# An output step's results ahead of the next pair's masks and exponentials, in the order of VectorE and ScalarE

## The edit

On VectorE the step's results of step p-1 now come ahead of `masks(p + 1)`, in every iteration. On ScalarE they come ahead of `expo(p + 1)`, except where s is 2 or 5 (the squares and the reciprocal root of the layernorm), which stay behind it. Operations, tiles, semaphores and TensorE's order are the same.

```diff
@@ local_scalar
             for p in range(NP + 9):
+                if has_step(p - 1) and (p - 1) % 8 not in (2, 5):
+                    step(p - 1)
                 if p + 1 < NP:
                     expo(p + 1)
-                if has_step(p - 1):
+                if has_step(p - 1) and (p - 1) % 8 in (2, 5):
                     step(p - 1)
@@ local_vector
             for p in range(NP + 9):
                 w, s = p // 8, p % 8
+                if has_step(p - 1):
+                    step(p - 1)
                 if p + 1 < NP:
                     masks(p + 1)
-                if has_step(p - 1):
-                    step(p - 1)
                 if 1 <= w <= 8 and s == 4:
```

## The computation

```python
# attention of one layer: local windows of 256, plus 64 pooled latents
Q, K, V = x @ wq, x @ wk, x @ wv                      # 16 heads of 64
p = softmax(where(mask, Qb @ Kw.T / 8, -inf))          # a block of 256 queries, 512 keys
local = p @ Vw
rem = (softmax(where(lmask, GQ @ GK.T / 8, -inf)) @ GV) @ r_out_w
gl, gr = sigmoid(Q . gate_local_w), sigmoid(Q . gate_remote_w)
x1 = layernorm(x + (gl * local + gr * rem) @ w_out)
# then: router with top 2 of 8 experts, the experts' FFN, and a second layernorm
out = layernorm(x1 + ffn(x1))
```

## Where the time went without the edit

| | |
|---|---|
| median of 3 runs | 2223.54 us |
| profiled execution | 2227.83 us |
| its span, slowest core (7) | 2225.9 us |
| TensorE matmul busy | 1790.0 us, 80% |
| VectorE busy | 608.3 us, 27% |
| ScalarE busy | 527.1 us, 24% |
| mean granted TensorE clock, core 7 | 0.864 |

### One profiled run, no edit

One profiled execution on the slowest core, in us unless ns is written; L12 is line 12 of the kernel. 1 busy time (PEld: TensorE's weight loads), 2 busy tenths in 40 slices (PEclk: granted clock), 3 DMA queues, 4 the chain that ended last, 5 costly groups with the idle time before them and its releaser, 6 DMA issues.

```text
span 2225.9 us, 30246 instructions; the slowest of 8 cores (2174.6 to 2225.9 us)
## 1 busy us (share of the span) xinstructions
PE 1790.0 (80%) x10705; PEld 950.6 (43%) x10705; DVE 608.3 (27%) x1562; ACT 527.1 (24%) x1013; POOL 748.5 (34%) x751
## 2 busy tenths in 40 slices
PE   5899966666666650399999999999999999999910
PEld 3334423444434420265474564554545545455400
DVE  0122154343443435111312212223121222221122
ACT  1101263232233210041041130311402204022035
POOL 1110000001010103544456555665656656545210
PEclk9999966666676665699999999999999999999955
DMA  6643140113131111756699897888988889879256
GB/s 98 96 82 68 20 105 15 48 41 41 48 48 48 29 29 18 135 97 98 119 146 146 142 159 122 155 140 150 149 142 148 145 147 155 140 125 168 39 134 205
DMA packets 105472, 230.42 MB, mean 104 GB/s; under 512 B 47480, under 2 KB 48504, under 8 KB 103872
## 3 DMA queue, kind: packets, MB, share of 16 engines
q0 software_dynamic: 94752, 193.01, 52.9%
q1 hardware_dynamic: 10576, 35.48, 5.5%
HBM read 610.30 MB, written 43.45 MB: 294 GB/s over the span
## 4 chain that ended last, share of the span: by engine, by line
PE 74%; DMA 7%; issue 7%; DVE 5%; ACT 5%; another core or an unknown queue 2%; DVEq 0%; ACTq 0%; SPq 0%; POOL 0%; POOLq 0%
PE pb L1251 26%; PE pb L1276 25%; PE pb L666 4%; PE pb L365 4%; DMA x_st<-x_comb 3%; PE pb L686 2%; DMA out<-yb 2%; PE pb L353 2%; PE pb L329 2%; ACT Pt L720 2%; PE pb L655 2%; DMA x1s<-yb,toku 1%; PE pb L594 1%; DVE rgb L799 1%
## 5 line engine op out<-in xcount | busy, mean ns | idle before, releaser
L1251 PE MATMUL pb<-xT,ring 128*128 128x512 bf16 (+3 forms) x4096 | 583.6, 303 | 21.7 <-ACT hT L1291 14.5
L1276 PE MATMUL pb<-ring,hT 128*128 128x512 bf16 x2624 | 568.7, 379 | 5.7 <-issue 5.7
L1291 ACT ACTIVATE hT<-pb,b1t 128x512 bf16<-128x512 f32 (+3 forms) x512 | 254.5, 533 | 856.5 <-PE pb L1251 742.3
L1251 PEld LDWEIGHTS pb<-xT,ring 128*128 128x128 bf16 x4096 | 347.7, 98 | 253.1 <-issue 31.4
L1276 PEld LDWEIGHTS pb<-ring,hT 128*128 128x128 bf16 x2624 | 256.4, 98 | 314.7 <-issue 8.1
L1157 POOL DMA_INDIRECT ring<-w,widx x256 | 252.6, 987 | 377.5 <-PE pb L1276 148.9
L1341 DVE COPY ring<-ring 128x2048 bf16<-128x2048 bf16 x256 | 180.9, 725 | 476.8 <-DMA ring<-w,widx 466.9
L1166 POOL DMA_INDIRECT ring<-w,widx x256 | 265.9, 1038 | 89.0 <-issue 67.6
L865 POOL DMA_DIRECT2D x1b<-xr x16 | 8.8, 552 | 473.4 <-DVE xr L830 473.4
L720 ACT ACTIVATE Pt<-pb 128x512 bf16<-128x512 f32 x192 | 100.8, 597 | 259.6 <-PE pb L594 248.9
L1321 DVE TENSOR_SCALAR yb<-pb,ment 128x512 f32<-128x512 f32 x82 | 60.8, 750 | 187.6 <-PE pb L1276 167.0
(11 more groups left out here) (186 smaller groups left out, 1302.4 us busy)
## 6 DMA issues: line engine op xcount, KB each, us to landing
x_st<-x_comb POOLq DMA_DIRECT2D x34, 256.0 KB, 5.2
xr<-x_comb SPq DMA_DIRECT2D x16, 512.0 KB, 3.4
x1s<-xr SPq DMA_DIRECT2D x16, 512.0 KB, 2.7
ring<-w,widx POOLq DMA_INDIRECT x512
yb<-x1s SPq DMA_DIRECT2D x16, 512.0 KB, 4.3
out<-yb SPq DMA_DIRECT2D x16, 512.0 KB, 5.0
x1b<-xr POOLq DMA_DIRECT2D x16, 256.0 KB, 3.8
wA<-wk POOLq DMA_DIRECT2D x2, 1024.0 KB, 22.7
```

The costliest lines, as they stand in the source:

```text
L1251: ins = e.matmul(PB[bk][:, 0:n], ring[s][:, j * 2048 + kc * 256 + fi * 128: j * 2048 + kc * 256 + fi * 128 + 128], xt[:, kc * 768 + col:kc ...
L1276: ins = e.matmul(PB[bk][:, :], hT[:, ft * 768 + b * 128:ft * 768 + (b + 1) * 128], ring[b // XS[g]][:, j * 2048 + f4 * 512:j * 2048 + (f4 ...
L1291: e.activation(hT[:, ft * 768 + col:ft * 768 + col + n], PB[2 + 2 * s + ft % 2][:, 0:n], AF.Gelu, bias=b1t[g % 2][:, s * 32 + ft:s * 32 + ...
```

## Measured

Faster: a run takes 4.7% less time than it did.

With the change the kernel takes 2135.35 us on the median, 2115.79 us at the least; its time is 0.9527 of the kernel before (95% interval 0.9498 to 0.9557), about 105 us less of 2223.5. The profiled execution took 2120.32 us, with a span of 2118.3 us on its slowest core (core 3). Some executions of either kernel are slowed on one half of the chip's cores; the ratio leaves them out, the medians do not.

A forecast was written before the change was run, and what follows sets the result against it. It took the local attention stage to be bound by a chain between TensorE and the other two engines, no engine full. 2223.5 us less 131 of waits and 20 of clock gave 2072 us, range 2025 to 2112 us.

The forecast's parts named there:

- the chain: Local attention stage: bound by work going back and forth between TensorE and VectorE/ScalarE; late results cost TensorE 141.5 us.
- the count of the waits left: Local attention stage: 10 us of TensorE's 141.5 us of waits for results would stay, so 131 us less.
- faster by over 2%: Whole kernel: chance 0.93 of this outcome, beside 0.05 for within 2% and 0.02 for slower.
- masks and exponentials, made later, are not missed: Local attention stage: no work is added, and masks made later are wanted only one pair on.
- The strongest way to a loss: Local stage: TensorE waits for late masks instead, 32 times about a microsecond more, giving 2255 us; slower had chance 0.02.
- The gated sum: Step after the remote part's projection: 0 to 0.8 us of wait stays, 0.3 on the mean, 5 us over 16 steps.
- The other results: Remaining output steps of local attention: results of 0.6 to 1.5 us fit wholly under scores and values.
- the prediction had 2.2: After the remote part's projection: VectorE's two multiplications, sum and gap end about 2.2 us after it.
- the clock, put at 20 us: Local attention stage: fewer pauses keep the granted clock, 0.64 on the mean, high for longer; 20 us less.
- the sum: Local attention stage: 131 us of waits gone plus 20 us from the clock, giving 2072 us for the kernel.

## Looking back

### Why the prediction missed: the chain was right, the count of the waits left was not

**Right: what bounds the stage, and that it would be freed.** TensorE started each output step only when the previous step's results were out of PSUM, and these stood behind the next pair's exponentials and masks. With them ahead, TensorE's waits for results fell from 141.5 us on the slowest core before to 60.1 on the slowest core after, and the kernel's time fell by 4.7%, all of it in the local attention stage (107.3 of 107.6 us of span). The forecast of faster by over 2% held. VectorE's order is the main cause: alone it took 75.9 us off the stage on the mean of the cores (kernel ratio 0.9671), ScalarE's order alone 17.2 us (ratio 0.9937), both 121.9 us.

**Right: masks and exponentials, made later, are not missed.** The strongest way to a loss was that TensorE would wait for masks. It waited 0.7 us for one in the whole stage on the slowest core, and 2.2 us at the most on the others.

**Wrong: 10 us of waits left, 131 us gone. This is the step that failed.** On the slowest core 60.1 us of waits for results were left, so 81.4 us were gone and not 131. The 50 us too many are of three kinds. With the expert routing moved behind the stage, 42.5 us are left on core 0 (42.1 to 43.5 on the eight cores): so some 32.5 us are the results' own latency, counted too low. 8.1 us are a stall, told below. The other 9.5 us or so are the routing, which the count left out.

**The routing.** The count read one window without routing and carried it over all of them. Three of the stage's eight windows also hold a batch of expert routing, a chain of small VectorE operations of about 6.7 us between two results. The changed kernel's timeline on its slowest core in such a window (start, duration), VectorE:

```profile
439.91 0.16 DVE L906 TENSOR_REDUCE rt_m<-lg 128x4 f32<-128x16 f32 x1
...
445.62 0.96 DVE L949 TENSOR_TENSOR Mrun<-Mrun,Mb 128x8 bf16<-128x8 bf16 x4 [0.17 <-DVE Mb L945]
446.60 0.69 DVE L813 SCALAR_TENSOR_TENSOR xr<-xr,pb 128x512 f32<-128x512 f32 x1
...
447.21 0.68 DVE L815 SCALAR_TENSOR_TENSOR xr<-xr,pb 128x512 f32<-128x512 f32 x1
```

and TensorE:

```profile
439.74 2.54 PE L666 MATMUL pb<-wo_t,combT 128*128 128x512 bf16 x11
...
443.23 0.53 PE L642 MATMUL pb<-Vt,Pt 128*128 128x65 bf16 x12
448.27 3.57 PE L655 MATMUL pb<-ro_s,GQT 128*128 128x512 bf16 x8 [4.51 <-DVE xr L815]
```

The output projection ended at 442.3 us, but VectorE was in the routing until 446.6, so its result came at 447.9 and TensorE waited 4.51 us. The kernel before has the same routing in the same place; its slack hid it, as the wait ahead of this projection was 20.3 us with the routing in the stage and without it. With the routing moved out, the stage shortened by 4.5 us in the old order and by 29.8 in the new one, on the mean of the cores. These 25.3 us between the two are not VectorE's delay alone, as the stalls told below went with it. In cores 4 to 7, which had none, the new order's stage shortened by 18.3 us.

**The results' own latency.** The largest of the 42.5 us is the gated sum: 18.5 us in 16 steps, 1.2 us each, where 0.3 us were allowed. The other results, which were to fit wholly under scores and values, leave 24.0 us. TensorE's timeline in a window without routing, changed kernel, slowest core:

```profile
486.91 3.57 PE L655 MATMUL pb<-ro_s,GQT 128*128 128x512 bf16 x8
...
491.60 0.52 PE L642 MATMUL pb<-Vt,Pt 128*128 128x65 bf16 x12
493.07 0.61 PE L661 MATMUL pb<-ubf_s,comb 128*128 128x128 bf16 x8 [0.95 <-DVE comb L806]
```

From the end of the projection (490.5) to the first transpose are 2.6 us of VectorE's work and handing over, where the prediction had 2.2, and scores and values cover 1.6 of them. The granted clock there is 0.50 in the projection (486.9 to 490.5 us) and 0.96 in the scores and values right behind it (490.5 to 492.1 us).

**Wrong in size, the other way: the clock, put at 20 us.** The stage's granted clock went from 0.65 to 0.73 on the slowest core and to 0.77 on core 7, and the same 2181 matmuls took 39.8 us less there and 50.8 us less here (336.1 to 296.4 and to 285.3). That fewer pauses are enough to raise it, with the results in their old order, was shown by filling about 43 us of the pauses with idle matmuls: the clock went to 0.70 and the stage's own matmuls took 24.2 us less on core 7. The Trainium skill, "TensorE: Matmul & The Clock Gate", Part 1, says that the throttled state is the default and that activity releases it. The traces agree, at 0.65, 0.70 and 0.73 to 0.77 as pauses shrink.

The two errors partly cancel, and that is luck. Without routing in either kernel the reordering takes 147.2 us off the stage, close to the 151 us (131 and 20) of the sum. But on core 5 of these two kernels the waits for results fell by 93 us (136.3 to 43.1) and the matmuls took 54 us less (337.3 to 283.1).

**Not foreseen: stalls in half of the cores.** In the profiled execution cores 0 to 3 have two stalls each in the middle of a pair's scores, 3.7 to 9.5 us long, 10.9 to 18.5 us in all, and cores 4 to 7 none. In the one shown here, on the slowest core, TensorE, VectorE and ScalarE stood still together for about 9 us, while GpSimd went on with its writes for half of that time:

```profile
466.10 0.42 PE L606 MATMUL pb<-QT,KT 64*128 64x128 bf16 x2
...
470.22 0.98 POOL L1018 DMA_INDIRECT lists<-meta,rowi  x1 [0.27 <-issue]
...
475.04 0.60 ACT L733 ACTIVATE xtf<-pb 128x512 f32<-128x512 f32 x1 [9.32 <-remote]
475.06 0.69 DVE L825 COPY xtf<-pb 128x512 f32<-128x512 f32 x1 [9.74 <-remote]
475.23 0.37 PE L606 MATMUL pb<-QT,KT 64*128 64x128 bf16 x2 [8.71 <-remote]
```

Each of these cores has a third stall at the third batch of the routing. The profile puts it down as a wait ahead of a router matmul, 3.1, 4.7, 7.1 and 8.1 us long on cores 0 to 3, but the copy that TensorE waited for had itself stood still:

```profile
670.34 0.60 ACT L733 ACTIVATE xtf<-pb 128x512 f32<-128x512 f32 x1 [6.71 <-remote]
670.36 0.69 DVE L825 COPY xtf<-pb 128x512 f32<-128x512 f32 x1 [2.07 <-remote]
...
671.41 3.56 PE L686 MATMUL pb<-lrw_s,xtf 128*128 128x12 f32 x16 [8.08 <-DVE xtf L825]
```

So the slowest core lost 24.6 us to stalls, and the mean of the eight cores 10.0 us. All come while or just after GpSimd writes the routing's lists. The new order is not needed for them: with ScalarE's order alone changed cores 0 to 3 have them too (6.9 to 9.7 us in two, and a third), and the kernel before has shorter ones in cores 5 to 7 (two of about 2 us, and 4.2 us on core 7 at the third batch). With routing and writes moved out, none is left on any of the eight cores, and the two halves of the cores are level (342.4 and 345.0 us); this is one execution. Which of the two brings them, and why in these cores, was not tried and stays open: cores 4 to 7 do the same writes without a stall.

So the gain of the slowest core, 107 us, is 147 us of reordering, less 25 us that go with the routing, stalls included, less some 15 us by which the slowest core gains less than the mean. Its stalls, 24.6 us against 10.0 on the mean, are of the size of those 15.

### What to carry to other kernels

When an engine's queue is put in the order in which its results are waited for, read the waits of every kind of iteration, not of one: work that slack hid (here 6.7 us of small operations in three of eight windows, and 18 us of stage) shows up as a wait once the chain is tighter. After a pause is removed, count on more than its length where TensorE's granted clock is low for its pauses: here some 40 to 50 us of matmul time came on top of 68 to 91 us of waits. And price the next wait with the clock that its covering matmuls will get, and with the handing over between engines: here a result that was to cost 0.3 us a step cost 1.2 us.

### What the runs showed of the hardware

Idle matmuls, whose results nobody reads, raised the granted clock of a stage with pauses from 0.65 to 0.70 on core 7, and its own matmuls took 311.9 us for 336.1. The stage with 1168 matmuls more did not get longer: 488.0 us on the mean of the cores for 495.4, a difference that is within what single cores differ by (488.0 to 506.1 us).

TensorE, VectorE and ScalarE of a core can stand still together for 2 to 9.5 us around small indirect writes of GpSimd, in one half of the cores and hardly or not at all in the other. Such a stall is not always listed as one: the longest wait for a copy of VectorE, 8.1 us, was one too.
